# Agent attention on eight cores: the running maximum of the key scores reads its new tile from PSUM

**Profile.** How to read it: one execution, slowest core, us unless ns; L and a number is a source line. 1 busy time by engine, 2 the same in 40 slices (tenths; PEclk the granted TensorE clock), 3 DMA queues, 4 the chain that set the end, 5 groups by cost and what they waited for, 6 DMA issues and landing times.

```text
span 521.2 us, 7743 instructions; the slowest of 8 cores (514.1 to 521.2 us)
## 1 busy us (share of the span) xinstructions
PE 478.4 (92%) x2655; PEld 412.6 (79%) x2655; DVE 326.4 (63%) x729; ACT 221.6 (43%) x396; POOL 190.7 (37%) x301
## 2 busy tenths in 40 slices
PE   0389999899999998989999999899999999999996
PEld 0255999789588887778889999799688887889996
DVE  4763448895552367887676558886732254867774
ACT  0331343463440043437784554455321024657673
POOL 8320016462071037855583004554043005433320
PEclk9987999999999997879999999999999999989998
DMA  8751894000100139645795210000110017558642
GB/s 191 234 160 29 255 285 90 2 0 24 48 14 23 64 98 251 177 114 164 196 258 135 66 42 1 0 2 4 49 31 6 0 40 217 138 144 218 178 129 80
DMA packets 41145, 54.20 MB, mean 104 GB/s; under 512 B 9537, under 2 KB 27741, under 8 KB 41107
## 3 DMA queue, kind: packets, MB, share of 16 engines
q1 hardware_dynamic: 29891, 34.14, 22.5%
q0 software_dynamic: 6016, 11.09, 8.8%
q10 hardware_dynamic: 5200, 8.48, 5.6%
HBM read 40.29 MB, written 11.72 MB: 100 GB/s over the span
## 4 chain that ended last, share of the span: by engine, by line
PE 74%; DVE 14%; ACT 4%; issue 3%; DMA 3%; POOL 2%; SPq 0%; DVEq 0%; POOLq 0%
PE psum L1666 71%; DVE reg_f_r L1545 2%; PE psum L1867 2%; DVE reg_y L1377 1%; DMA xin<-in_x 1%; ACT reg_f_r L892 1%; ACT xn L898 1%; POOL reg_y L778 1%; DVE reg_y L1402 1%; DVE qmax L1401 1%; DVE reg_y L1580 1%; DVE reg_a L1393 1%; DMA agent_scratch<-reg_m 1%; DVE x_r L1419 1%; DVE reg_a_r L450 1%
## 5 line engine op out<-in xcount | busy, mean ns | idle before, releaser
L491 POOL DMA_DIRECT2D reg_a<-grid_scratch x94 | 56.3, 605 | 124.3 <-DMA grid_scratch<-reg_a 63.6
L1545 DVE TENSOR_TENSOR reg_f_r<-reg_a,reg_f_r 117x512 fp32r<-117x512 f32 x90 | 63.8, 709 | 39.9 <-ACT reg_f_r L892 39.5
L1097 ACT ACTIVATE reg_y<-psum 128x512 f32<-128x512 f32 x90 | 53.7, 596 | 65.3 <-PE psum L1666 65.3
L1666 PEld LDWEIGHTS psum<-op_dn,reg_y 128*128 128x128 f32 x512 | 71.5, 203 | 6.6 <-DVE reg_y L1580 0.8
L1666 PE MATMUL psum<-op_dn,reg_y 128*128 128x117 f32 (+5 forms) x512 | 70.6, 283 | 0.0
L1666 PE MATMUL psum<-reg_f_r,op_up 119*128 119x512 f32 x192 | 64.5, 446 | 5.8 <-DVE reg_f_r L1545 5.6
L892 ACT ACTIVATE reg_f_r<-reg_a 117x512 fp32r<-117x512 f32 x90 | 56.2, 624 | 8.6 <-DMA reg_a<-grid_scratch 5.5
L1666 PE MATMUL psum<-reg_a_r,reg_f_r 128*128 128x392 f32 x192 | 51.1, 347 | 0.0
L1666 PE MATMUL psum<-w_2T_hl_r,reg_y_r 128*128 128x512 f32 x128 | 44.3, 399 | 0.0
L1580 DVE TENSOR_SCALAR reg_y<-reg_y 128x512 f32<-128x512 f32 x90 | 42.4, 471 | 2.7 <-ACT reg_y L1097 2.6
L1666 PEld LDWEIGHTS psum<-reg_f_r,op_up 119*128 119x128 f32 x192 | 33.7, 202 | 12.3 <-DVE reg_f_r L1545 7.7
(11 more groups left out here) (207 smaller groups left out, 1015.4 us busy)
## 6 DMA issues: line engine op xcount, KB each, us to landing
reg_a<-grid_scratch POOLq DMA_DIRECT2D x68, 117.0 KB, 3.9
reg_a<-grid_scratch SPq DMA_DIRECT2D x60, 117.0 KB
xin<-in_x SPq DMA_DIRECT2D x8, 512.0 KB, 7.2
grid_scratch<-reg_a SPq DMA_DIRECT2D x32, 128.0 KB, 2.7
out<-x SPq DMA_DIRECT2D x16, 256.0 KB
reg_a<-grid_scratch POOLq DMA_DIRECT2D x26, 110.0 KB, 3.2
reg_a<-grid_scratch SPq DMA_DIRECT2D x26, 110.0 KB
reg_a<-in_x_turned SPq DMA_DIRECT2D x2, 1024.0 KB, 9.9
```

The source lines that it names most:

```text
L491: eng.dma_start(raw[0:rows * cols_, g % RAW, CELL * j:CELL * j + CELL], bass.AP(tensor=grid_dram.tensor, offset=cell(pair, k0, l0), ap=ste ...
L1097: act.activation(ypt[:, s % RING, :], psum[:, 6 + s % 2, :], ACT.Prelu, alpha=SLOPE).then_inc(leaky_ready, 1)
L1545: dve.tensor_tensor(win_lo[0:WIN_N, s % 2, :], raw[0:WIN_N, (STEPS * b + s) % RAW, :], win_hi[0:WIN_N, s % 2, :].bitcast(F32), ALU.subtrac ...
L1666: return pe.matmul(out_, lhsT, rhs, start=start, stop=stop, **kw)
```

**Timings so far.**

| what | value |
|---|---|
| times measured | 522.23 and 570.78 us (median 546.5) |
| the profiled execution | 522.95 us, span of its slowest core (core 4) 521.2 us |
| cores, undisturbed profile | 514.1 to 521.2 us, granted clock 0.963 to 0.981 |
| PE, PEld, DVE, ACT, POOL busy | 92%, 79%, 63%, 43%, 37% of the span |
| chain that ended last | PE 74%, DVE 14%, ACT 4%; DVE reg_y L1377 1% |
| 79 to 94 us, first image's scores | PE 14.95 of 15.00 us, DVE 12.91, POOL 9.29 |
| 94 to 102 us, end of its scores | PE 6.23 of 8.00 us, DVE 7.30, POOL 2.96 |
| 102 to 112 us, start of the aggregation | PE 9.75 of 10.00 us, DVE 8.57, POOL 6.43 |

**Task.**

```python
# layer 0, per image: agent attention over N = 1024 tokens, 8 heads, 49 agents
q = (x_flat @ q_w.T).reshape(B, N, HEADS, hd).transpose(0, 2, 1, 3)
kv = (x_flat @ kv_w.T).reshape(B, N, 2, HEADS, hd).transpose(2, 0, 3, 1, 4)
k, v = (kv[0], kv[1])
...
agent_attn = jax.nn.softmax(jnp.einsum('bhad,bhnd->bhan', a, k) * scale, axis=-1)
agg = jnp.einsum('bhan,bhnd->bhad', agent_attn, v)
q_attn = jax.nn.softmax(jnp.einsum('bhnd,bhad->bhna', q, a) * scale, axis=-1)
enh = jnp.einsum('bhna,bhad->bhnd', q_attn, agg)
...
# then a projection, an MLP with a residual; layer 1 is an up/down-sampling filter with a leaky ReLU
```

**Patch.** From tile 1 on, the running maximum reads the new tile's scores from PSUM bank `n % 2` and no longer from ScalarE's copy of them. Its wait is as before, for that copy; tile 0 is still read from the copy. The bank must now live until the maximum has read it, so for `n >= 3` TensorE waits, ahead of the key scores of tile `n`, for VectorE's query subtraction of tile `n - 3`, which VectorE issues after the maximum of tile `n - 2`.

```diff
@@ VectorE
                 def k_max(n):
 
                     dve.wait_ge(sT_ready, NT * b + n + 1)
-                    ins = dve.tensor_tensor(kmax_run, pT[:, 0, :] if n == 1 else kmax_run, pT[:, n, :], ALU.max)
+                    ins = dve.tensor_tensor(kmax_run, pT[:, 0, :] if n == 1 else kmax_run, psum[:, n % 2, 0:AGS], ALU.max)
                     if n < NT - 1:
                         link(ins)
                     else:
@@ TensorE, k_scores(n)
                     if n >= 2:
                         pe.wait_ge(sT_ready, NT * b + n - 1)
+                    if n >= 3:
+
+                        pe.wait_ge(qsub_ready, NT * b + n - 2)
                     pe.wait_ge(x_low, NT * b + n + 1)
                     for k in range(CT):
                         ins = mm3(psum[:, n % 2, 0:AGS], ring(n, 0)[:, k, :], ring(n, 1)[:, k, :],
```

**Effect.** Change in run time: -0.99%.

The changed kernel took 517.2 us (median) against 522.35 us before; the ratio is 0.9901, with a 95% interval of 0.9871 to 0.9931, or 3.6 to 6.7 us less. Forecast were 519.2 us and a range of 516.5 to 522.5 us.

The account below looks back on a forecast made before the run. In the score stage TensorE is nearly always busy and VectorE keeps pace; the stop at the final maximum's turning was to go nearly whole. 2 x 1.7 = 3.4 us off 522.4 us gave 519.2 us, range 516.5 to 522.5 us.

Parts of the forecast that it names:

- Main cause: Score stage, maxima of steps 4 to 6: a PSUM source ends exclusion with GpSimd's subtraction, 1.64 to about 0.56 us each.
- two VectorE subtractions beside GpSimd multiplications: Score stage, evidence for the exclusion: 0.87 us with both sources in SBUF (77.48 us), 0.56 us with a PSUM source (87.23 us).
- The path to the end: Of 6.5 us VectorE time saved, only TensorE's stop at the final maximum's turning counts, 1.77 us per image; what follows moves along.
- The link that it had wrong: Final maximum follows ScalarE's copy of the last score tile, started at 98.00 us because its preceding exponential waits for VectorE.
- The step that missed: Gain per image: 1.7 us, from the stop at the turning; TensorE never stops for VectorE between steps 2 and 6.
- The added wait: TensorE's wait for the query subtraction of step n-3, finished over 2 us before TensorE asks; priced at nothing.
- The feared loss: Steps 3 to 7: holding the PSUM bank makes TensorE wait about 0.5 us, ten times, eating the gain: 524 us.

**Why the prediction was right, and where it was short.**

Step *n* here is the round of VectorE's loop in which it takes the running maximum over tile *n* of an image; `x_rest` is VectorE's subtraction for the low part of the next tile, with two SBUF sources; the turning is TensorE's transposition of the finished maximum, after tile 7.

**Main cause.** In the kernel before, the maxima of steps 4, 5 and 6 of each image took 1.64 to 1.66 us instead of 0.56, because they read both sources from SBUF while GpSimd ran a subtraction that also reads SBUF. With the new tile read from PSUM all maxima take 548 to 564 ns on core 0, and one that is put back on the copy, at step 6 or at step 4 alone, takes 1.65 us again while the others stay short. That is the half that lies with the source. The other half was shown without touching the maximum: with GpSimd's five subtractions per image replaced by fills, which read nothing and are over when the maximum begins, and both sources still in SBUF, the median was 559 ns and the kernel took 517.1 us, against 517.2 us for the changed kernel. So it takes both, the two SBUF sources and the subtraction beside them. The Trainium skill, "SBUF — State Buffer", section "SBUF: two separate sides", states this rule: a VectorE instruction with two SBUF inputs and a GpSimd instruction that reads SBUF share a port pair as an exclusive lock, and the later one fully blocks. The traces here agree: beside GpSimd's subtraction the maximum takes 1.08 us more with two SBUF sources and nothing more with one of them in PSUM, and a GpSimd fill beside `x_rest` took 0.53 us, against 0.52 us without such a neighbour.

**Who waits for whom.** Core 0 of the kernel before, VectorE and GpSimd at step 6:

```profile
91.90 0.72 DVE L1241 TENSOR_TENSOR reg_f_r<-xn,reg_f_r 128x512 fp32r<-128x512 f32 x1
92.04 1.73 POOL L450 TENSOR_TENSOR reg_a_r<-reg_a,xn_r 128x512 fp32r<-128x512 f32 x1
92.55 1.64 DVE L1377 TENSOR_TENSOR reg_y<-reg_y,reg_a 128x392 f32<-128x392 f32 x1
```

By these rows VectorE's `x_rest` comes first. GpSimd's subtraction begins during it and takes 1.73 us, 0.45 us more than the 1.28 us it takes with nothing of two SBUF sources beside it, and the maximum, the last to begin, takes 1.08 us more than its 0.56. The standing time is inside the durations of the rows; nothing is shown as idle.

The prediction had argued for this conflict also from two VectorE subtractions beside GpSimd multiplications, 0.87 us with two SBUF sources and 0.56 us with one in PSUM. That comparison is weaker than it looks, since the first has 128x512 elements and the second 128x384: the first takes 0.69 us where GpSimd does nothing beside it (71.53 us on core 0), so 0.18 us of the difference of 0.31 us are left for the conflict.

**The path to the end: right, but for one link.** The prediction said that not all of the time saved on VectorE (1.08 us for each of three maxima, some 3.2 us per image) would count, and that what counts is TensorE's stop ahead of the turning of the final maximum, 1.77 us per image. The stop fell to 0.19 us, and nothing was given back behind the last maximum of image 2: the mean time from there to the end is 181.7 us before and 181.8 us after. The link that it had wrong is what holds the final maximum. It named ScalarE's copy of the last score tile, which started at 98.00 us on the slowest core of the kernel before. VectorE on that core:

```profile
98.70 0.28 DVE L1422 TENSOR_TENSOR reg_y_r<-psum,reg_y_r 32x128 fp32r<-32x128 f32 x1
99.02 0.59 DVE L1377 TENSOR_TENSOR reg_y<-reg_y,reg_a 128x392 f32<-128x392 f32 x1
```

The copy took 0.49 us and was over at 98.49 us, and the maximum began at 99.02 us, right behind VectorE's own work ahead of it in its order (the split of turned queries, L1419 and L1422). Both follow the same ScalarE exponential behind VectorE's late step 6, so the sum did not suffer. In the changed kernel the copy waits for TensorE's scores, as the prediction said (0.31 us idle, started at 92.80 us on that core), and the maximum starts at 93.40 us, again right behind the split (until 93.37 us) and 0.1 us after the end of the copy.

**Why 3.2 us turned into 2.2.** TensorE needs 4.74 us for a step. VectorE, with long maxima, needed 5.46 (between the starts of two maxima, 87.09 and 92.55 us on core 0), so it fell behind by 0.7 us a step, three times. With the long maximum put back at step 6 alone, the time from the first to the last maximum of an image grew by 0.7 us of its 1.08; at step 4 alone, by 0.26 us, since VectorE regained 0.25 us at each of the following steps.

**The step that missed: the size per image.** The prediction put the gain at 1.7 us per image, the stop and nothing else, and said that TensorE never stops for VectorE between steps 2 and 6. Measured were 2.2 us per image; the forecast of 3.4 us in all lies just below the measured interval of 3.6 to 6.7 us, though the time lies in the forecast range. The stop gave 1.58 us (1.77 less 0.19). The rest stood in small delays without a mark in the idle column of the matmuls. The turnings of the query tiles (and, last, of the maximum) on core 0, before and then after:

```profile
77.65 0.66 PE L1876 MATMUL psum<-ident,reg_y 128*128 128x128 f32 x4
82.45 0.60 PE L1876 MATMUL psum<-ident,reg_y 128*128 128x128 f32 x4
87.18 0.60 PE L1876 MATMUL psum<-ident,reg_y 128*128 128x128 f32 x4
92.13 0.66 PE L1876 MATMUL psum<-ident,reg_y 128*128 128x128 f32 x4
98.00 0.65 PE L1810 MATMUL psum<-ident,reg_y 128*98 128x128 f32 x4 [1.77 <-DVE reg_y L1377]
```

```profile
77.45 0.60 PE L1879 MATMUL psum<-ident,reg_y 128*128 128x128 f32 x4
82.19 0.60 PE L1879 MATMUL psum<-ident,reg_y 128*128 128x128 f32 x4
86.93 0.60 PE L1879 MATMUL psum<-ident,reg_y 128*128 128x128 f32 x4
91.67 0.60 PE L1879 MATMUL psum<-ident,reg_y 128*128 128x128 f32 x4
95.68 0.64 PE L1813 MATMUL psum<-ident,reg_y 128*98 128x128 f32 x4 [0.19 <-DVE reg_y L1377]
```

The distances from one row to the next are 4.80, 4.73, 4.95, 5.87 us before and 4.74, 4.74, 4.74, 4.01 us after. From the maximum of tile 1 (67.53 and 67.45 us) to the first turning it is 10.12 and 10.00 us. So 0.12 + 0.06 = 0.18 us were lost around the first turning, 0.21 ahead of the fourth, and 1.86 ahead of the last, of which the visible stop explains 1.58. The first and the fourth are the two that the list of waits of the kernel before shows, on core 0 between 66 and 100 us, and that of the changed kernel does not:

```profile
PEld psum L1876 <- POOL reg_y L822: 0.7, 2, 0.4
```

TensorE's weight loads waited there for GpSimd's query product. At the fourth turning that product waits for VectorE's reciprocal, which comes behind the late maxima; at the first the product was itself 0.74 us long, beside a maximum of 0.70 us, and 0.42 us after the change. With the fills in place of GpSimd's subtractions this conflict at step 3 stayed (0.74 and 0.70 us), and the time from the first to the last maximum was 27.78 us against 27.61, a difference of the same size, 0.17 us. The remaining 0.28 us of the last distance, within 0.01 us, lie ahead of the key scores of tile 7: their first matmul began 0.64 us after the start of the turning (92.77 to 92.13), and 0.35 us after the change (92.02 to 91.67). These scores wait for the low part of tile 7, which VectorE finished only at 92.62 us; that this wait is the cause is read from the program's order, and was not tested alone.

**The added wait: right.** The change makes TensorE wait, ahead of the key scores of a tile, until VectorE is done with the bank, and the prediction priced that at nothing. Put alone into the kernel before, this wait gave a ratio of 0.9985 (0.9943 to 1.0026), with the stop unchanged at 1.8 us. The feared loss, TensorE held up by the kept bank, did not come: in the changed kernel, on core 0, the query subtraction that the scores of tile 7 wait for ended at 88.36 us, and those scores began at 92.02 us.

**What stays open.** Two images of 2.2 us make 4.4 us; the measured 5.2 us (3.6 to 6.7) agree with that and don't tell it from a slightly larger gain. In the two profiled executions, 1.1 us of the 5.1 us lay ahead of the first instruction that the change touches.

**What to carry to other kernels.**

Look at the minimum and the median of one instruction form: where they differ as 559 and 1168 ns, the long ones may be standing for another engine, and a timeline of VectorE and GpSimd side by side shows whether they coincide with its work. A VectorE operation with two SBUF sources that runs beside GpSimd's reads can be freed by taking one source from PSUM, if the bank can be held that long at no cost. Price such a gain not by the time that VectorE saves but by how far it lags behind TensorE at the next point where TensorE needs it, and add the short delays that the matmuls' idle column does not show (here some 0.6 of 2.2 us, most of them waits of weight loads).

**What the runs showed of the hardware.**

GpSimd's fill of a 128x512 tile took 0.53 us beside a VectorE subtraction with two SBUF sources (0.72 us), while GpSimd's subtraction of the same size took 1.73 us in that place, and 1.28 us at step 3 of the changed kernel (77.15 us on core 0), where VectorE runs nothing with two SBUF sources beside it. VectorE's maximum of 128x392 fp32 took 559 ns with SBUF sources and 562 ns with one from PSUM.
